# A Mamba stage on eight cores: the remainder of a bf16 split in PSUM, and a new order of calls

## The chip, the cores and the metric

The kernel runs on the 8 cores of one Trainium2 chip. Each core works on 4 of 32 images, and no core waits for another. The metric is the device time in microseconds of the slowest core. Engines: TensorE (PE, its weight loads PEld), VectorE (DVE), ScalarE (ACT), GpSimd (POOL) and SyncE (SP, which issues the DMAs). Each has its own queue of instructions and works through it in order; they meet at semaphores.

## The reference

A tower of a patch embedding and eight further blocks on 32 x 36 tokens of 192 channels. The change lies in one block, a stack of 16 Mamba layers:

```python
def mamba_layer(x, p):
    in_w, cw, cb, xp_w, dtw, dtb, a_log, dp, ow, nw = p
    h = rmsnorm(x, nw)
    xz = jnp.einsum('blh,ch->blc', h, in_w)
    u, z = jnp.split(xz, 2, axis=-1)
    u = jax.nn.silu(causal_conv(u, cw, cb))
    proj = jnp.einsum('bli,ci->blc', u, xp_w)
    dt_r, Bm, Cm = (proj[..., :R], proj[..., R:R + N], proj[..., R + N:])
    dt = jax.nn.softplus(jnp.einsum('blr,ir->bli', dt_r, dtw) + dtb)
    A = -jnp.exp(a_log)
    y = selective_scan(u, dt, A, Bm, Cm, dp)   # h = exp(dt A) h + dt u B; y = sum over N of h C, + u D
    y = y * jax.nn.silu(z)
    return x + jnp.einsum('bli,hi->blh', y, ow)
```

with 384 inner channels, N = 16 states, R = 48, a convolution of 4 taps, and a scan over the 36 tokens of each image.

## The kernel before, in words

`l3_mamba` (from L1313) runs 32 steps: 16 layers times 2 groups of 2 images (72 columns, W). Channels lie on partitions, the 384 inner channels in 3 chunks of 72 columns, so a tensor over all of them has 216 columns. The 16 states are 8 units of 2 states; a unit's tensor has 432 columns. Two halves of a layer alternate, so step s + 1 starts on its projections while step s is in its scan. The work of a step, with the engine:

- `square` (L1418, ScalarE), `mean` (L1426, TensorE), `root` (L1439 to L1444, ScalarE): 1 / rms. `u_proj` and `z_proj` (L1473, TensorE), `scale_u` (L1504) and `scale_x` (L1452, VectorE).
- `taps` (L1519, L1523, VectorE), 12 instructions of the convolution, in PSUM bank 0; `clip_u` (L1530, VectorE), `exp_u` (L1539 to L1543, ScalarE, three functions), `silu_u` (L1563, VectorE). The same for z: `clip_z` (L1536), `exp_z`, `silu_z` (L1571).
- `low_proj` (L1581), `bc_proj` (L1608), `dt_proj` (L1600), TensorE. `copy_low` (L1592, ScalarE) between. `exp_dt` (L1639 to L1648, ScalarE, four functions: abs, exp, half, log), `series_dt` (L1654) and `soften` (L1661, L1667, VectorE) make dt, `dt_u` (L1674) makes dt u.
- `split` (L1620 to L1628, VectorE): B and C, 96 partitions x 72 columns in PSUM, are split into three bf16 parts in four instructions: a cast to `first`, `rest` = made - first, a cast of `rest` to `second`, and the third part, written with the others to `parts`. The semaphores split1 to split4 count them.
- `fill` 0 to 5 (L1692, TensorE): products of `parts` with one-hot weights, which spread rows of B (even) and C (odd) over 128 partitions in PSUM; `copy_rows` 0 to 2 (L1705, ScalarE) copies the C rows to SBUF for GpSimd.
- Decays exp(dt A): units 0 to 3 by `decays` (L1720, ScalarE, 3 functions for a state), units 4 to 7 by `exponents` (L1733, GpSimd) and `unit_decays` (L1745, ScalarE).
- For each unit `drive` (L1762, VectorE, dt u B into one of two PSUM banks, so drive n waits for scan n - 2), `scan` (L1784, VectorE), `read_pool` (L1771, GpSimd, times C, in place in `hid`) and `sum_y` (L1805, TensorE, a sum over states in PSUM).
- `skip_y` (L1797, TensorE, waits for the gate of the step before), `gate` (L1817, VectorE, needs sum 7 and silu z), `out_proj` (L1828, TensorE), `add_out` (L1836, VectorE).
- `set_a` (L1849, L1851) and `fold_norm` (L1463), ScalarE, prepare the next layer's weights in every other step. `load_layer` (SP, L1294) waits for `add_out`.

The order of each engine is written out by hand in the last functions of the stage (L1861 to L1967), a loop over steps with calls for steps s - 1, s and s + 1; a call for a step that doesn't exist issues nothing. TensorE's is:

```python
for s in range(-1, STEPS + 1):
    fill(pe, s, 1); sum_y(pe, s - 1, 6); fill(pe, s, 2); sum_y(pe, s - 1, 7)
    skip_y(pe, s); out_proj(pe, s - 1); fill(pe, s, 3); sum_y(pe, s, 0)
    mean(pe, s + 1); fill(pe, s, 4); u_proj(pe, s + 1); sum_y(pe, s, 1)
    z_proj(pe, s + 1); sum_y(pe, s, 2); sum_y(pe, s, 3); fill(pe, s, 5); sum_y(pe, s, 4)
    low_proj(pe, s + 1); bc_proj(pe, s + 1); dt_proj(pe, s + 1); fill(pe, s + 1, 0); sum_y(pe, s, 5)
```

Of the kernel before, what the change touches and what calls it, by code (L numbers as in the profile page):

```python
# [87 lines left out]
def build(nc, a, out):  # L88
# [11 lines left out]
    with ctx:  # L100
# [1212 lines left out]
        def l3_mamba():  # L1313
# [15 lines left out]
            with ExitStack() as st:  # L1329
# [12 lines left out]
                rest = sb(st, "m_rest", [3 * BCR, W])  # L1342
# [167 lines left out]
                def taps(dve, s):  # L1510
                    if not there(s):
                        return
                    if s:
                        dve.wait_ge(sem["split2"], s)
# [97 lines left out]

                def split(dve, s):
# [8 lines left out]
                    dve.scalar_tensor_tensor(rest[:, :], first[:, :], rest_of[:, 0:1], made, ALU.mult, ALU.add).then_inc(sem["split2"], 1)  # L1622
                    dve.wait_ge(sem["split2"], s + 1)
                    dve.tensor_copy(second[:, :], rest[:, :]).then_inc(sem["split3"], 1)
# [3 lines left out]
                    dve.scalar_tensor_tensor(parts[:, s % 2, :], second[:, :], rest_of[:, 1:2], rest[:, :], ALU.mult,  # L1628
                                             ALU.add).then_inc(sem["split4"], 1)

# [222 lines left out]
                with nc.Block() as block:  # L1853
# [8 lines left out]
                    def _(pool):  # L1862
# [3 lines left out]
                        for s in range(-3, STEPS):  # L1866
                            read_pool(pool, s + 2, 3)
                            read_pool(pool, s + 2, 4)
                            exponents(pool, s + 2, 6)
                            exponents(pool, s + 2, 7)  # L1870
                            read_pool(pool, s + 2, 5)
                            read_pool(pool, s + 2, 6)
                            read_pool(pool, s + 2, 7)
                            exponents(pool, s + 3, 4)
                            read_pool(pool, s + 3, 0)
                            read_pool(pool, s + 3, 1)
                            exponents(pool, s + 3, 5)
                            read_pool(pool, s + 3, 2)
# [28 lines left out]
                    def _(act):  # L1907
# [3 lines left out]
                        for s in range(0, STEPS + 1):  # L1911
                            copy_rows(act, s - 1, 0)
                            decays(act, s - 1, 2)
# [4 lines left out]
                            unit_decays(act, s - 1, 4)  # L1918
                            decays(act, s - 1, 7)
                            square(act, s)  # L1920
                            copy_rows(act, s - 1, 1)
                            root(act, s)
                            unit_decays(act, s - 1, 5)
                            fold_norm_next(act, s)
                            exp_u(act, s)
                            unit_decays(act, s - 1, 6)
                            set_a_next(act, s)
                            copy_low(act, s)
                            unit_decays(act, s - 1, 7)
                            copy_rows(act, s - 1, 2)  # L1930
                            exp_dt(act, s)
                            exp_z(act, s)
                            decays(act, s, 0)
                            decays(act, s, 1)

                    @block.vector
                    def _(dve):
                        for s in range(-1, STEPS + 1):
                            add_out(dve, s - 1)
                            drive(dve, s, 4)  # L1940
                            scan(dve, s, 3)
                            scan(dve, s, 4)
                            drive(dve, s, 5)
                            scale_u(dve, s + 1)
                            scale_x(dve, s + 1)
                            taps(dve, s + 1)
                            clip_u(dve, s + 1)
                            drive(dve, s, 6)
                            scan(dve, s, 5)
                            silu_u(dve, s + 1)  # L1950
                            drive(dve, s, 7)
                            scan(dve, s, 6)
                            split(dve, s + 1)
                            clip_z(dve, s + 1)
# [8 lines left out]
                            drive(dve, s + 1, 2)  # L1963
                            gate(dve, s)
                            scan(dve, s + 1, 1)
                            scan(dve, s + 1, 2)
                            drive(dve, s + 1, 3)  # L1967

            with ExitStack() as st:
                fw = sb(st, "final_w", [CP, KC])  # L1970
# [208 lines left out]
```

## Time and profile before

| | |
|---|---|
| time, median of 3 runs | 983.28 us (982.63 to 988.53) |
| the profiled execution | 988.91 us; span of its slowest core, 7, 987.1 us |
| spans of the cores | 973.9 (core 6) to 987.1 us (core 7); core 3 981.1 |
| mean granted TensorE clock | 0.771 to 0.781 of full speed |
| busy share of core 7's span | PE 79%, PEld 69%, DVE 73%, ACT 56%, POOL 41% |
| gates on core 7 | 32, the first at 310.0, the last at 947.9 us |

The profile shows one execution on the slowest core, and the traces of the other cores beside it. "Granted clock" is the share of TensorE's full 2.4 GHz that it was given; it has two levels, 1.00 and 0.50 (2.4 and 1.2 GHz), so a mean over a stretch says how much of it had which. Two instructions of one engine overlap a little, so the cost of one in a full queue is the distance between two starts, not its duration.

### The profile page before, as it was taken

To read this page: it belongs to the slowest core of one execution; us is meant where nothing else is said; L and a number is where in the kernel's file an instruction comes from. 1 tells how busy PE (TensorE), PEld (TensorE's weight loads), DVE (VectorE), ACT (ScalarE), POOL (GpSimd) and SP (SyncE) were. 2 spreads that over 40 slices of the span, in tenths; PEclk is the share of its full clock that TensorE was granted. 3 is DMA by queue.
4 is the path that set the end of the run, shared out by engine and by line. 5 is a ranking of instruction groups with operands and counts; after the bars stand their busy time and mean duration, and the time that the engine had idled before them with its cause. 6 is when DMAs were issued, how large, how long until landed. Compare 5 with 4: busy or idle time off the path is not lost. (4 is left out here: it accounts for less than half of the span.)

```text
span 987.1 us, 17006 instructions; the slowest of 8 cores (973.9 to 987.1 us)
## 1 busy us (share of the span) xinstructions
PE 783.6 (79%) x5386; PEld 679.2 (69%) x5386; DVE 719.7 (73%) x1709; ACT 551.6 (56%) x1722; POOL 402.5 (41%) x409
## 2 busy tenths in 40 slices
PE   3856768767678987888888888888888888888856
PEld 3645657657667766877777777777777767777745
DVE  1363324231177899799999999999999999999931
ACT  2132232223355668476677866778757786677721
POOL 1000000010034455466655666556655566555630
PEclk9856857665657799678887788878978797887865
DMA  7203223300000101020110101201101011000010
GB/s 180 87 1 112 67 58 100 101 1 1 1 0 1 58 2 58 1 58 6 55 59 1 58 13 47 59 2 58 35 25 59 1 59 31 29 1 1 1 35 5
DMA packets 17265, 37.67 MB, mean 38 GB/s; under 512 B 4407, under 2 KB 11088, under 8 KB 16952
## 3 DMA queue, kind: packets, MB, share of 16 engines
q1 hardware_dynamic: 17176, 36.59, 13.1%
q8 instruction: 43, 0.70, 0.3%
q14 instruction: 46, 0.38, 0.1%
HBM read 36.47 MB, written 0.11 MB: 37 GB/s over the span
## 5 line engine op out<-in xcount | busy, mean ns | idle before, releaser
L1771 POOL TENSOR_TENSOR m_hid<-m_hid,m_rows 128x432 f32<-128x432 f32 x256 | 279.8, 1098 | 272.7 <-DVE m_hid L1784 212.5
L1805 PE MATMUL ps<-m_hid,ident 128*128 128x216 f32 x1024 | 308.9, 441 | 2.2 <-POOL m_hid L1771 2.0
L1784 DVE TENSOR_TENSOR_SCAN m_hid<-m_decay,ps 128x432 f32<-128x432 f32 x256 | 261.2, 1041 | 0.9 <-ACT m_decay L1720 0.6
L1805 PEld LDWEIGHTS ps<-m_hid,ident 128*128 128x128 f32 x1024 | 220.7, 239 | 8.2 <-POOL m_hid L1771 3.9
L1720 ACT ACTIVATE m_decay<-m_dt,m_a_neg 128x70 f32<-128x70 f32 x768 | 196.8, 340 | 0.0
L1762 DVE TENSOR_TENSOR ps<-m_dtu,ps 128x432 f32<-128x432 f32 x256 | 150.8, 601 | 1.1
L1733 POOL TENSOR_TENSOR m_exponent<-m_dt,m_a_neg 128x432 f32<-128x432 f32 x128 | 116.4, 919 | 18.4 <-DVE m_dt L1667 18.4
L1692 PE MATMUL ps<-m_parts,m_pick 96*128 96x72 bf16 x1024 | 81.3, 225 | 45.4 <-DVE m_parts L1628 35.2
L1692 PEld LDWEIGHTS ps<-m_parts,m_pick 96*128 96x128 bf16 x1024 | 68.5, 118 | 68.1 <-DVE m_parts L1628 39.6
L1539 ACT ACTIVATE m_eu<-m_eu 128x216 f32<-128x216 f32 x32 | 12.3, 383 | 110.1 <-DVE m_eu L1530 110.1
L1745 ACT ACTIVATE m_decay<-m_exponent 128x420 f32<-128x420 f32 x128 | 69.0, 539 | 4.4 <-POOL m_exponent L1733 4.3
L267 POOL MEMSET at_v<- 72x408 f32 x3 | 1.3, 434 | 147.1 <-SPq L258 84.4
L1473 PEld LDWEIGHTS ps<-m_hn,m_w_in 96*128 96x128 f32 x384 | 50.7, 209 | 15.0 <-issue 14.9
L1519 DVE SCALAR_TENSOR_TENSOR ps<-m_us,m_w_mid,ps 128x70 f32<-128x70 f32 (+2 forms) x288 | 59.1, 282 | 0.0
L1473 PE MATMUL ps<-m_hn,m_w_in 96*128 96x72 f32 x384 | 53.7, 295 | 6.2 <-DVE m_hn L1452 6.2
L1473 PE MATMUL ps<-xn,m_w_in 96*128 96x72 f32 x384 | 54.2, 296 | 0.0
L1797 PEld LDWEIGHTS ps<-m_u,m_diag_d 128*128 128x128 f32 x192 | 26.7, 210 | 39.0 <-issue 39.0
L1473 PEld LDWEIGHTS ps<-xn,m_w_in 96*128 96x128 f32 x384 | 50.4, 209 | 0.0
L1797 PE MATMUL ps<-m_u,m_diag_d 128*128 128x72 f32 x192 | 30.7, 301 | 24.5 <-DVE m_yz L1817 24.5
L1705 ACT ACTIVATE m_rows<-ps 128x432 f32<-128x432 f32 (+1 forms) x96 | 44.9, 468 | 0.0
L1828 PE MATMUL ps<-m_yz,m_w_scan 128*96 128x72 f32 x384 | 43.6, 271 | 0.5 <-DVE m_yz L1817 0.5
L1828 PEld LDWEIGHTS ps<-m_yz,m_w_scan 128*96 128x96 f32 x384 | 40.8, 186 | 1.1 <-DVE m_yz L1817 1.1
(279 smaller groups left out, 1158.9 us busy)
## 6 DMA issues: line engine op xcount, KB each, us to landing
m_w_in<-in_m_w_in SPq DMA_DIRECT2D x16, 576.0 KB
m_w_scan<-in_m_w_scan SPq DMA_DIRECT2D x16, 313.5 KB
m_w_mid<-in_m_w_mid SPq DMA_DIRECT2D x16, 223.5 KB
m_diag_d<-in_m_diag_d SPq DMA_DIRECT2D x16, 192.0 KB
moe_w<-in_moe_w SPq DMA_DIRECT2D x2, 1344.0 KB, 10.0
f_w<-in_f_w SPq DMA_DIRECT2D x4, 576.0 KB, 5.3
m_w_dt<-in_m_w_dt SPq DMA_DIRECT2D x16, 73.5 KB
f_w<-in_f_w SPq DMA_DIRECT2D x2, 384.0 KB
```

What stands on the lines that cost most here:

```text
L1473: last = pe.matmul(place, w_in[:, slot(s), k, first_col:first_col + 128], source[:, k, :], start=k == 0, stop=k == KC - 1)
L1519: dve.scalar_tensor_tensor(o, images(us[:, j, :])[:, :, :N - back], conv_w(s, j, 3 - back), o, ALU.mult, ALU.add).then_inc(sem["tapped"], 1)
L1692: last = pe.matmul(ps[:, row_bank(s, f), at * W:(at + 1) * W], pick[:, place, :], parts[:, s % 2, :], start=True, stop=True)
L1720: last = act.activation(images(decay[:, s % 2, n, j, :])[:, :, 1:], images(dt[:, s % 2, j, :])[:, :, 1:], ACT.Exp, scale=a_neg[:, slot(s), ...
L1733: engine.tensor_tensor(exponent_of(unit), every_state(dt[:, s % 2, :, :]), scales, ALU.mult).then_inc(sem["exponents_made"], 1)
L1745: act.activation(unit_of(decay, s, unit).rearrange(every_image, t=N)[:, :, 1:], exponent_of(unit).rearrange(every_image, t=N)[:, :, 1:], A ...
L1762: dve.tensor_tensor(driven(unit).rearrange("p (n j t) -> p n j t", n=STATES_PER_UNIT, j=JC), every_state(dtu[:, s % 2, :, :]), row_of_dve( ...
L1771: pool.tensor_tensor(mine, mine, spread(rows[:, s % 2, unit, :]), ALU.mult).then_inc(sem["pool_read"], 1)
L1784: dve.tensor_tensor_scan(unit_of(hid, s, unit).rearrange("p n j t -> p (n j t)"), unit_of(decay, s, unit).rearrange("p n j t -> p (n j t)" ...
L1797: pe.matmul(chunk(Y_BANK, j), diag_d[:, slot(s), j, :], u_of(s)[:, j, :], start=j == 0, stop=False, skip_group_check=True)
L1805: last = pe.matmul(ps[:, Y_BANK, :JW], ident[:, :], hid[:, s % 2, n, :, :].rearrange("p j t -> p (j t)"), start=False, stop=unit == SUM_OR ...
L1828: last = pe.matmul(ps[:CP, OUT_BANK, m * W:(m + 1) * W], w_scan[:, slot(s), j, ST + 1 + m * CP:ST + 1 + (m + 1) * CP], yz[:, j, :], start= ...
```

## The change

`rest` moves from an SBUF tile to columns 288 to 359 of PSUM bank 0, the bank of the convolution. The taps wait for split4 of the step before instead of split2. The calls of GpSimd, ScalarE and VectorE are in another order; TensorE's and SP's aren't changed.

```diff
--- before.py
+++ after.py
@@ -1339,7 +1339,6 @@
                 zs = sb(st, "m_zs", [128, 2, JC, W])
                 low = sb(st, "m_low", [DR + 1, W])
                 first = sb(st, "m_first", [3 * BCR, W], BF16)
-                rest = sb(st, "m_rest", [3 * BCR, W])
                 second = sb(st, "m_second", [3 * BCR, W], BF16)
                 parts = sb(st, "m_parts", [3 * BCR, 2, W], BF16)
                 size = sb(st, "m_size", [128, JW])
@@ -1511,7 +1510,7 @@
                     if not there(s):
                         return
                     if s:
-                        dve.wait_ge(sem["split2"], s)
+                        dve.wait_ge(sem["split4"], s)
                     for i, (j, back) in enumerate(TAP_ORDER):
                         if back:
                             dve.wait_ge(sem["tapped"], TAPS * s + TAP_ORDER.index((j, back - 1)) + 1)
@@ -1610,6 +1609,9 @@
                     last.then_inc(sem["bc_made"], 1)
 
 
+                def rest_at():
+                    return ps[:3 * BCR, CONV_BANK, JW + W:JW + 2 * W]
+
                 def split(dve, s):
                     if not there(s):
                         return
@@ -1619,15 +1621,14 @@
                         dve.wait_ge(sem["pick_got"], 32)
                     dve.tensor_copy(first[:, :], made).then_inc(sem["split1"], 1)
                     dve.wait_ge(sem["split1"], s + 1)
-                    dve.scalar_tensor_tensor(rest[:, :], first[:, :], rest_of[:, 0:1], made, ALU.mult, ALU.add).then_inc(sem["split2"], 1)
+                    dve.scalar_tensor_tensor(rest_at(), first[:, :], rest_of[:, 0:1], made, ALU.mult, ALU.add).then_inc(sem["split2"], 1)
                     dve.wait_ge(sem["split2"], s + 1)
-                    dve.tensor_copy(second[:, :], rest[:, :]).then_inc(sem["split3"], 1)
+                    dve.tensor_copy(second[:, :], rest_at()).then_inc(sem["split3"], 1)
                     dve.wait_ge(sem["split3"], s + 1)
                     if s >= 2:
                         dve.wait_ge(sem["filled"], FILLS * (s - 1))
-                    dve.scalar_tensor_tensor(parts[:, s % 2, :], second[:, :], rest_of[:, 1:2], rest[:, :], ALU.mult,
+                    dve.scalar_tensor_tensor(parts[:, s % 2, :], second[:, :], rest_of[:, 1:2], rest_at(), ALU.mult,
                                              ALU.add).then_inc(sem["split4"], 1)
-
 
                 def half_of():
                     return ps[:, DT_BANK, JW:2 * JW]
@@ -1863,19 +1864,19 @@
                         starts = decay[:, :, :, :, :].rearrange("p s n j (b t) -> p (s n j b) t", t=N)[:, :, 0:1]
                         pool.memset(starts, 0.0)
                         pool.memset(low[:, :], 1.0).then_inc(sem["cleared"], 1)
-                        for s in range(-3, STEPS):
-                            read_pool(pool, s + 2, 3)
-                            read_pool(pool, s + 2, 4)
+                        for s in range(-2, STEPS):
+                            read_pool(pool, s + 1, 2)
+                            read_pool(pool, s + 1, 3)
+                            read_pool(pool, s + 1, 4)
+                            read_pool(pool, s + 1, 5)
+                            read_pool(pool, s + 1, 6)
+                            read_pool(pool, s + 1, 7)
+                            read_pool(pool, s + 2, 0)
+                            read_pool(pool, s + 2, 1)
+                            exponents(pool, s + 2, 4)
+                            exponents(pool, s + 2, 5)
                             exponents(pool, s + 2, 6)
                             exponents(pool, s + 2, 7)
-                            read_pool(pool, s + 2, 5)
-                            read_pool(pool, s + 2, 6)
-                            read_pool(pool, s + 2, 7)
-                            exponents(pool, s + 3, 4)
-                            read_pool(pool, s + 3, 0)
-                            read_pool(pool, s + 3, 1)
-                            exponents(pool, s + 3, 5)
-                            read_pool(pool, s + 3, 2)
 
                     @block.tensor
                     def _(pe):
@@ -1908,50 +1909,54 @@
                         act.preload_act_table_set(LOG_EXP_TABLES)
                         fold_norm(act, 0)
                         set_a(act, 0)
-                        for s in range(0, STEPS + 1):
+                        for s in range(0, STEPS + 2):
+                            set_a_next(act, s - 1)
+                            fold_norm_next(act, s - 1)
+                            exp_u(act, s - 1)
+                            exp_z(act, s - 1)
+                            copy_low(act, s - 1)
+                            copy_rows(act, s - 2, 2)
+                            unit_decays(act, s - 2, 7)
+                            exp_dt(act, s - 1)
+                            decays(act, s - 1, 0)
                             copy_rows(act, s - 1, 0)
+                            decays(act, s - 1, 1)
                             decays(act, s - 1, 2)
                             decays(act, s - 1, 3)
                             decays(act, s - 1, 4)
                             decays(act, s - 1, 5)
                             decays(act, s - 1, 6)
-                            unit_decays(act, s - 1, 4)
                             decays(act, s - 1, 7)
                             square(act, s)
                             copy_rows(act, s - 1, 1)
+                            unit_decays(act, s - 1, 4)
+                            unit_decays(act, s - 1, 5)
                             root(act, s)
-                            unit_decays(act, s - 1, 5)
-                            fold_norm_next(act, s)
-                            exp_u(act, s)
                             unit_decays(act, s - 1, 6)
-                            set_a_next(act, s)
-                            copy_low(act, s)
-                            unit_decays(act, s - 1, 7)
-                            copy_rows(act, s - 1, 2)
-                            exp_dt(act, s)
-                            exp_z(act, s)
-                            decays(act, s, 0)
-                            decays(act, s, 1)
 
                     @block.vector
                     def _(dve):
                         for s in range(-1, STEPS + 1):
+                            drive(dve, s, 2)
+                            scan(dve, s, 1)
+                            scan(dve, s, 2)
                             add_out(dve, s - 1)
+                            drive(dve, s, 3)
                             drive(dve, s, 4)
                             scan(dve, s, 3)
                             scan(dve, s, 4)
-                            drive(dve, s, 5)
                             scale_u(dve, s + 1)
                             scale_x(dve, s + 1)
                             taps(dve, s + 1)
+                            drive(dve, s, 5)
                             clip_u(dve, s + 1)
-                            drive(dve, s, 6)
+                            clip_z(dve, s + 1)
                             scan(dve, s, 5)
                             silu_u(dve, s + 1)
-                            drive(dve, s, 7)
+                            drive(dve, s, 6)
                             scan(dve, s, 6)
                             split(dve, s + 1)
-                            clip_z(dve, s + 1)
+                            drive(dve, s, 7)
                             series_dt(dve, s + 1)
                             soften(dve, s + 1)
                             scan(dve, s, 7)
@@ -1960,11 +1965,7 @@
                             drive(dve, s + 1, 0)
                             drive(dve, s + 1, 1)
                             scan(dve, s + 1, 0)
-                            drive(dve, s + 1, 2)
                             gate(dve, s)
-                            scan(dve, s + 1, 1)
-                            scan(dve, s + 1, 2)
-                            drive(dve, s + 1, 3)
 
             with ExitStack() as st:
                 fw = sb(st, "final_w", [CP, KC])
```

## Rows read from the trace of the kernel before

**Rows 1.** Windows, core 3, gates: us, busy PE PEld DVE ACT POOL, PEclk

```profile
560.73:581.15 20.42, 17.89 (x128) 15.38 (x128) 19.62 (x44) 13.65 (x47) 12.20 (x13) 0.83 0.01 2
581.15:600.93 19.78, 16.55 (x128) 14.41 (x128) 19.53 (x44) 15.04 (x48) 11.59 (x13) 0.90 0.24 73
600.93:620.70 19.77, 16.70 (x128) 14.37 (x128) 19.53 (x45) 13.65 (x47) 12.20 (x13) 0.91 0.01 2
620.70:640.72 20.02, 17.03 (x128) 14.38 (x128) 19.62 (x45) 15.93 (x52) 12.47 (x13) 0.89 0.23 71
640.72:663.13 22.41, 20.09 (x128) 17.81 (x128) 19.83 (x45) 14.05 (x49) 12.62 (x13) 0.73 0.01 1
```

**Rows 2.** Windows of core 7, gate to gate, two neighbouring steps

```profile
376.16:395.93 19.77, 15.20 (x128) 13.14 (x128) 19.53 (x45) 15.67 (x51) 12.21 (x13) 1.00 0.25 73
395.93:422.37 26.44, 22.71 (x128) 20.86 (x128) 19.88 (x45) 13.64 (x47) 12.21 (x13) 0.68 0.00 1
```

**Rows 3.** Two casts of the split: one source line, then one group by form

```profile
L1624 DVE CAST m_second<-m_rest x32: 194/896/1132, 279.0 to 927.6; 96x72 bf16<-96x72 f32 x32
...
L1620 DVE CAST m_first<-ps 96x72 bf16<-96x72 f32 x29 | 5.9, 203 | 2.8 <-PE ps L1608 2.8
```

**Rows 4.** Timeline, VectorE, core 7, one step: start, us, engine, line

```profile
579.77 0.90 DVE L1624 CAST m_second<-m_rest 96x72 bf16<-96x72 f32 x1
580.70 0.29 DVE L1628 SCALAR_TENSOR_TENSOR m_parts<-m_second,m_rest_of,m_rest 96x72 bf16<-96x72 bf16 x1
580.91 0.37 DVE L1536 TENSOR_SCALAR m_ez<-ps 128x216 f32<-128x216 f32 x1
581.20 0.38 DVE L1654 TENSOR_TENSOR ps<-ps,m_ed 128x216 f32<-128x216 f32 x1
...
582.33 1.04 DVE L1784 TENSOR_TENSOR_SCAN m_hid<-m_decay,ps 128x432 f32<-128x432 f32 x1
583.29 0.36 DVE L1674 TENSOR_TENSOR m_dtu<-m_dt,m_u 128x216 f32<-128x216 f32 x1
...
583.85 1.12 DVE L1762 TENSOR_TENSOR ps<-m_dtu,ps 128x432 f32<-128x432 f32 x2
584.88 1.05 DVE L1784 TENSOR_TENSOR_SCAN m_hid<-m_decay,ps 128x432 f32<-128x432 f32 x1
585.96 0.61 DVE L1762 TENSOR_TENSOR ps<-m_dtu,ps 128x432 f32<-128x432 f32 x1
587.12 0.38 DVE L1817 TENSOR_TENSOR m_yz<-m_zs,ps 128x216 f32<-128x216 f32 x1 [0.55 <-PE ps L1805]
...
596.11 0.38 DVE L1530 TENSOR_SCALAR m_eu<-ps 128x216 f32<-128x216 f32 x1
```

**Rows 5.** Timeline, GpSimd, the same step

```profile
579.52 1.09 POOL L1771 TENSOR_TENSOR m_hid<-m_hid,m_rows 128x432 f32<-128x432 f32 x1 [0.74 <-ACT m_rows L1705]
583.52 1.10 POOL L1771 TENSOR_TENSOR m_hid<-m_hid,m_rows 128x432 f32<-128x432 f32 x1 [2.90 <-DVE m_hid L1784]
...
589.67 0.92 POOL L1733 TENSOR_TENSOR m_exponent<-m_dt,m_a_neg 128x432 f32<-128x432 f32 x1
```

**Rows 6.** Timeline, ScalarE, the same step

```profile
580.75 0.35 ACT L1647 ACTIVATE ps<-m_ed 128x216 f32<-128x216 f32 x1
...
591.23 0.32 ACT L1439 ACTIVATE m_lg<-ps,eps 128x72 f32<-128x72 f32 x1 [0.34 <-PE ps L1426]
...
596.53 0.38 ACT L1539 ACTIVATE m_eu<-m_eu 128x216 f32<-128x216 f32 x1 [2.44 <-DVE m_eu L1530]
...
597.36 0.38 ACT L1543 ACTIVATE m_eu<-m_eu 128x216 f32<-128x216 f32 x1
```

**Rows 7.** Timeline, TensorE, the same step

```profile
581.04 0.54 PE L1692 MATMUL ps<-m_parts,m_pick 96*128 96x72 bf16 x6 [1.13 <-DVE m_parts L1628]
...
596.69 0.97 PE L1805 MATMUL ps<-m_hid,ident 128*128 128x216 f32 x4
```

**Rows 8.** Timeline, VectorE, core 7, the step of 26.44 us

```profile
399.93 0.30 DVE L1836 TENSOR_TENSOR xn<-xn,ps 96x144 f32<-96x144 f32 x1 [1.21 <-PE ps L1828]
```

## The prediction

> **What bounds the kernel now.** I read first the stretch that the diff touches, the 32 steps of the Mamba stage, cut from gate to gate with the busy time of every engine. Core 3 first, which spans 981.1 us, near the median of the cores; five steps in a row, a pattern that comes again through the stage [rows 1]: 20.42, 19.78, 19.77, 20.02 and 22.41 us, in all 102.40, so 20.48 each. VectorE is busy 19.5 to 19.8 us in every one of them, TensorE 16.6 to 20.1, ScalarE and GpSimd far less. So VectorE sets the short steps (19.53 busy of 19.78), and what makes the others longer isn't VectorE's work, which is the same. It is the granted clock: 0.90 in the short steps, 0.83 in the 20.42 one, 0.73 in the 22.41 one. Core 7, the slowest, shows the two ends [rows 2]: 19.77 us with the clock at 1.00 throughout, and the next step 26.44 with 0.68. That one step is why core 7 ends 6 us behind core 3.
>
> Then the order of VectorE in one 20.42 us step [rows 4]. Two things stand out. The second cast of the split takes 0.90 us, from 579.77 to 580.67, although it has 72 columns; and before the gate VectorE sits idle 0.55 us for TensorE.
>
> **The cast.** The cast `m_second<-m_rest` takes 194 ns at least, 896 in the median and 1132 at most, while the cast of the same shape from PSUM has a mean of 203 [rows 3]. In the step shown GpSimd works on `m_hid` from 579.52 for 1.09 us, to 580.61 [rows 5], and the cast ends just behind it: it waits for GpSimd. The change reads `rest` from PSUM, so I price the cast as the other one from PSUM: start to start 0.24 in place of 0.93 (579.77 to 580.70), so 0.69 saved per step. Bounds: 0 (it still waits) and 0.93. That `rest` is written to PSUM I price at nothing: the taps write PSUM all the time, and no one else uses these columns. The taps' new wait (split4 of the step before) is satisfied half a step earlier by VectorE's own order: nothing.
>
> The Trainium skill, SBUF — State Buffer, section Who interferes with whom, says the same as this row: a cast with both sides in SBUF may use the port pair shared with GpSimd, and whoever has it holds it for the whole instruction. Against the change stands VectorE: DVE Perf Modes, section Why PSUM operands drop a tier: an fp32 source in PSUM loses the double rate. By that rule the cast would lose what it now has with GpSimd idle, and the rows bound that loss at 203 minus 194, so 9 ns; it doesn't change the sum.
>
> **VectorE's new order.** I lay it out from slots, start to start: a scan 0.96 (582.33 to 583.29), a drive 0.52 (two in 583.85 to 584.88), an operation on 216 columns 0.29 (580.91 to 581.20), and 0.12 more where an instruction needs the one just ahead of it (scan0 then drive2: 584.88 to 585.96, 1.08 in place of 0.96) [rows 4]. The set of instructions is unchanged. The gate comes right behind scan 0, which it doesn't need: 0.12 saved. A drive now stands between the last tap and `clip_u`: 0.12 saved. Scan 6 comes right behind the drive 6 that feeds it: 0.12 lost. Sum with the cast: 0.81 less, so a step without any wait is 19.77 - 0.81 = 18.96 us.
>
> **Waits that come up.** They take back most of this.
> - `series_dt` needs ScalarE's half (starts 580.75, and with it takes till some 581.10 [rows 6]) and now starts at 581.20, so its slack is 0.10. Against `silu_u` it moves up by 0.69 (cast) + 0.12 - 0.12 - 0.23 (drive 7 in place of `clip_z`, 0.52 - 0.29) - 0.12 (scan 6) = 0.34. ScalarE's chain hangs on TensorE's dt product, which hangs on `silu_u`, and can't follow. Wait: 0.34 - 0.10, with the hand-over some 0.27. Here the copy of `low` lies behind `exp_z` now, but that fills a gap in which ScalarE waits anyhow. `copy_rows` 2 and unit 7 only change places.
> - `silu_u` needs `exp_u`. Clip at 596.11, first exponential 596.53, the third starts 597.36 and takes 0.38, so 1.63 after the clip [rows 4, 6], some 1.67 with the hand-over. VectorE now has only `clip_z` and scan 5 between: 0.29 + 0.29 + 0.96 = 1.54. Wait: 0.12.
> - `scale_u` needs `root`, which stands behind units 4 and 5 now, which need their exponents from GpSimd, and these all stand behind its read 1. From the gate: gate and drive 2, scan 1 starts at 0.82; GpSimd's read starts 1.19 behind a scan's start (582.33 to 583.52) and takes 1.10, two exponents of 0.92 [rows 5]: 4.95. ScalarE then has unit 5 and two functions of 0.3 each, so 6.1. VectorE is there after the gate, three drives, four scans and `add_out`: 0.30 + 1.55 + 3.84 + 0.21 = 5.9. Wait: about 0.17. If GpSimd were slower by x, x comes on top. Scan 4, at 4.9, needs unit 4, done at some 4.6: covered by 0.3.
> - Reads 2 to 4 start after four exponents, so read 4 ends about 9.9 behind the gate. TensorE's sum 4 stands at 596.69 now, 9.57 behind it [rows 4, 7], and would start 0.3 later; the low product comes some 11.4 behind, so nothing is paid. `fill` 5 waits for drive 5, which is now behind the taps, at 9.5: it too fits in front of sum 4. `set_a` and `fold_norm` move to where ScalarE waits for `clip_u`. SP's weight loads follow `add_out`, which is 2.7 behind the gate as before. TensorE's order isn't touched.
>
> Sum of the waits 0.56 (bounds 0 and 1.1, twice that), so a short step is 18.96 + 0.56 = **19.5 us** instead of 19.77.
>
> **The gate.** Where the clock is low, TensorE runs without a gap from 581.04 [rows 7] (behind the split, start 580.70) up to the gate at 587.12: 6.42 from split4 to gate, by TensorE alone. VectorE needs 5.66 for its part now (0.21 + 0.52 + 0.27 wait + 0.41 + 0.42 + 0.30 + 0.96 + 0.56 + 1.03 + 0.96 + rounding). So VectorE idles 0.76 here instead of 0.55: moving drive 2 behind the gate took its filler away. That step is 19.5 + 0.8 = 20.3 (20.42 now). The 20.02 step becomes 19.9. In the 22.41 step the low clock lasts past the gate: `add_out` then sits idle 1.21 [rows 8], and still would; I get 22.1. The cycle 20.3, 19.5, 19.5, 19.9, 22.1 gives 101.3 / 5 = 20.26, 0.22 less than now: 31 steps x 0.22 = 7 us.
>
> But the place of the low stretch wanders through the steps [rows 1]: each short step lets it come later against the gate, until it lies across gate and out product, and the long step throws it back. Steps that are shorter by 0.3 get there sooner. With one short step less in the cycle: (20.3 + 19.5 + 19.9 + 22.1) / 4 = 20.45, a gain of 1 us in all. I take the middle, 4 us.
>
> The sum against the profiled execution: it took 988.9 us for a span of 987.1 on core 7, whose 26.44 us step isn't in every run; core 3 spans 981.1, plus the same 1.8 gives 982.9, which is the median of the runs shown, 983.3. 983.3 - 4 = **979 us**. Its own range is 973 to 987.
>
> **Rivals.**
> - *The waits don't appear* (ScalarE and GpSimd have more slack than I count). For it: GpSimd idles 8 us of each step. Against it: the slack of 0.10 is read off rows. Then 0.56 more comes off each step: 31 x 0.78 = 24, 959 us.
> - *The clock stays up.* The cast's wait is also idle time of TensorE (1.13 before the fill [rows 7]); the change cuts it to some 0.55, and the low level begins there. If it didn't fall any more, every step would be 19.5: 31 x 0.96 = 30, 953 us. Against it: TensorE gets new idle time ahead of sum 7 and the gate. The Trainium skill, TensorE: Matmul & The Clock Gate, section What's actually happening, says that the low clock is the default and activity lifts it; by that alone denser work would help.
> - *Slower: the low clock lands on gate and out product, and stays.* Core 7 shows the price: after a step with the clock at 1.00, 26.44 us, 6.67 over its neighbour [rows 2]. Now this is one step of 31, on one core. For it: short steps push the low stretch that way faster, and with read 7 and ScalarE's rows late, TensorE has, laid out from the same slots, some 1.1, 0.7 and 0.7 us of idle time in the 4 us around the gate. From two such steps more on the slowest core on it eats every gain (979 + 13 = 992); three give 999.
> - *The cast still waits.* Then there is 0.69 more on VectorE, 0.27 of it in place of the wait at `series_dt`: 31 x 0.42 = 13 on top, 992 at most, some 988 as the gate's idle time takes a part. Against it: all casts from PSUM show 203 [rows 3].
>
> **How the numbers follow.** Forecast 0.43, waits absent 0.19, clock up 0.09, low clock on the gate 0.25, cast still waits 0.04. Faster by over 1% (below 973.5) takes the two fast rivals and the forecast's edge: 0.31. Slower by over 1% (above 993) takes most of the fourth: 0.21. The rest, 0.48, is within 1%, which is about what a measurement of this kernel can tell from no change. The range is 957 to 1000: it holds the forecast, the absent waits and three steps of 26.4, and leaves out the clock that stays up, which goes below, and a worse count above.
>
> **What would show it.** Right: the cast at 0.20 in all steps; short steps of 19.5 with VectorE idle at `series_dt`, `silu_u` and `scale_u` for 0.56 in all; 0.76 idle before the gate where the clock is low; cycle mean 20.3 to 20.5. Wrong: short steps of 19.0 (no waits), a clock of 0.95 and more over the stage, or more steps over 24 us than one per core, with the clock low behind the gate.

## The result, and the profile after

| | before | after |
|---|---|---|
| time, median of 4 runs | 982.95 us | 998.33 us (998.17 to 999.7) |
| ratio | | 1.0134, 95% interval 1.0096 to 1.0172 |
| span of the slowest core | 987.1 us, core 7 | 997.9 us, core 0 |
| cores' spans | 973.9 to 987.1 | 980.8 to 997.9 |

The changed kernel is slower by 1.3%. The forecast was 979, and the time is that of the rival with the low clock on gate and out product (992, or 999 with three such steps more); that it meets the 999 so closely is partly luck, as the count of such steps below shows.

The page after, its first line and its shares of busy time; TensorE and VectorE are both busy for less long than before (783.6 and 719.7 us there), with the same instructions:

```profile
span 997.9 us, 17006 instructions; the slowest of 8 cores (980.8 to 997.9 us)
...
PE 772.2 (77%) x5386; PEld 669.7 (67%) x5386; DVE 704.1 (71%) x1709; ACT 554.3 (56%) x1722; POOL 401.1 (40%) x409
```

The cast, one source line, smallest / median / largest duration; it answers to [rows 3]:

```profile
L1626 DVE CAST m_second<-ps x32: 228/228/229, 277.9 to 939.5; 96x72 bf16<-96x72 f32 x32
```

It takes 228 ns each time. Nothing in it waits for GpSimd any more.

Six steps of core 0, from gate to gate, with the columns of [rows 1]:

```profile
307.88:327.46 19.58, 15.55 (x128) 13.11 (x128) 19.08 (x46) 13.81 (x48) 12.17 (x12) 1.00 0.00 1
327.46:347.04 19.58, 15.55 (x128) 13.10 (x128) 19.07 (x46) 15.82 (x52) 12.19 (x12) 1.00 0.24 74
347.04:368.92 21.88, 19.78 (x128) 17.45 (x128) 19.17 (x45) 13.68 (x48) 12.17 (x12) 0.77 0.00 1
368.92:388.49 19.57, 15.56 (x128) 13.11 (x128) 19.06 (x45) 15.83 (x52) 12.17 (x12) 1.00 0.24 74
388.49:408.06 19.57, 15.55 (x128) 13.11 (x128) 19.07 (x45) 13.80 (x48) 12.18 (x12) 1.00 0.00 1
408.06:433.87 25.81, 22.97 (x128) 20.97 (x128) 19.32 (x45) 15.74 (x52) 12.17 (x12) 0.67 0.19 56
```

VectorE is busy 19.06 to 19.32 us in each of these, 0.5 less than in [rows 1]. Four steps take 19.57 or 19.58 us with the clock at 1.00 throughout; before, only two steps of all cores have 1.00, both on core 7 (one is in [rows 2]), and the usual short step has 0.90. But each run of two ends in a step with 0.77 or 0.67, and it costs 21.88 or 25.81. Core 0 has seven steps over 24 us among its 31, and its mean step is (960.5 - 307.9) / 31 = 21.05 us; on core 3 of the kernel before it is (943.3 - 307.8) / 31 = 20.50, with one step over 24.

Over the eight cores there are 39 such steps after, 2 to 7 on a core and never the first of the stage. Before there are seven: the first step of the stage on six cores (26.55 to 26.59 us, core 3 among them), and the 26.44 of core 7 in [rows 2]. So the prediction's "one step of 31, on one core" is a misreading, and core 7 was not 6 us behind core 3 for that one step: it reached its first gate 2.2 us later (310.0 to 307.8), lost 2.4 between the first and the last gate and 1.3 behind it.

How VectorE goes through a short step there (timeline, columns as in [rows 4]):

```profile
392.41 1.99 DVE L1785 TENSOR_TENSOR_SCAN m_hid<-m_decay,ps 128x432 f32<-128x432 f32 x2
394.50 0.38 DVE L1503 TENSOR_TENSOR m_us<-ps,m_rs 128x216 f32<-128x216 f32 x1
...
398.64 1.04 DVE L1785 TENSOR_TENSOR_SCAN m_hid<-m_decay,ps 128x432 f32<-128x432 f32 x1
399.70 0.38 DVE L1562 TENSOR_TENSOR m_u<-m_eu,ps 128x216 f32<-128x216 f32 x1
400.00 0.60 DVE L1763 TENSOR_TENSOR ps<-m_dtu,ps 128x432 f32<-128x432 f32 x1
400.69 1.05 DVE L1785 TENSOR_TENSOR_SCAN m_hid<-m_decay,ps 128x432 f32<-128x432 f32 x1
...
402.23 0.23 DVE L1626 CAST m_second<-ps 96x72 bf16<-96x72 f32 x1
402.49 0.28 DVE L1630 SCALAR_TENSOR_TENSOR m_parts<-m_second,m_rest_of,ps 96x72 bf16<-96x72 bf16 x1
402.70 0.60 DVE L1763 TENSOR_TENSOR ps<-m_dtu,ps 128x432 f32<-128x432 f32 x1
403.41 0.39 DVE L1655 TENSOR_TENSOR ps<-ps,m_ed 128x216 f32<-128x216 f32 x1
...
408.06 0.35 DVE L1818 TENSOR_TENSOR m_yz<-m_zs,ps 128x216 f32<-128x216 f32 x1
```

The reader is to take the gaps from the starts. The second cast and the operation behind it start 0.26 apart (402.23 to 402.49; 0.93 in [rows 4]). `scale_u` starts 2.09 behind two scans that take 1.91, `silu_u` 1.06 behind a scan that takes 0.96, `series_dt` 0.71 behind a drive that takes 0.52: waits of 0.18, 0.10 and 0.19. Scan 6 starts 0.69 behind its drive, of which 0.17 is their dependency. The gate comes without any wait, at 408.06.

TensorE ahead of that gate, and behind it (the fill, sum 7, skip, out product):

```profile
402.84 0.37 PE L1693 MATMUL ps<-m_parts,m_pick 96*128 96x72 bf16 x6 [0.65 <-DVE m_parts L1630]
...
406.06 0.36 PE L1693 MATMUL ps<-m_parts,m_pick 96*128 96x72 bf16 x6 [1.04 <-ACT m_rows L1706]
406.88 1.00 PE L1806 MATMUL ps<-m_hid,ident 128*128 128x216 f32 x4 [0.46 <-POOL m_hid L1772]
408.56 1.52 PE L1798 MATMUL ps<-m_u,m_diag_d 128*128 128x72 f32 x6 [0.68 <-DVE m_yz L1818]
409.88 2.13 PE L1829 MATMUL ps<-m_yz,m_w_scan 128*96 128x72 f32 x12
```

It stands idle 1.04 us for ScalarE's rows, 0.46 for GpSimd's read 7, 0.68 for the gate: 2.18 us of the 3.5 between 405.0 and 408.56. Then the skip product takes 1.52 us where it takes 0.86 at full clock (at 388.99, one step earlier), so the clock is low. Windows of the same core show for how long:

```profile
408.50:425.30 16.80, 16.74 (x78) 16.19 (x79) 12.74 (x29) 9.55 (x29) 9.77 (x10) 0.50 0.30 86
```

16.8 us at 0.50, which is 1.2 GHz. VectorE waits three times in that step, and each time for TensorE:

```profile
412.05 0.30 DVE L1837 TENSOR_TENSOR xn<-xn,ps 96x144 f32<-96x144 f32 x1 [1.21 <-PE ps L1829]
...
417.62 0.38 DVE L1503 TENSOR_TENSOR m_us<-ps,m_rs 128x216 f32<-128x216 f32 x1 [2.34 <-PE ps L1472]
...
427.22 0.23 DVE L1622 CAST m_first<-ps 96x72 bf16<-96x72 f32 x1 [2.31 <-PE ps L1607]
```

1.21 at `add_out`, as in [rows 8], 2.34 at `scale_u`, 2.31 at the split: 5.86 of the 6.24 us by which the step is longer than its neighbour.

The long step of core 7 before [rows 2] has the same thing ahead of it, TensorE's idle times at the gate:

```profile
394.02 0.36 PE L1692 MATMUL ps<-m_parts,m_pick 96*128 96x72 bf16 x6 [1.34 <-ACT m_rows L1705]
...
396.45 0.89 PE L1797 MATMUL ps<-m_u,m_diag_d 128*128 128x72 f32 x3 [1.26 <-DVE m_yz L1817]
```

The idle times alone don't decide it. On core 0 after, TensorE waits 1.04, 0.47 and 0.68 us around the gate at 388.49 too, and that step takes 19.57 at 1.00; on core 7 before, the same 1.34 and 1.26 stand around the gate at 376.16, ahead of a step of 19.77. Added up from 4.0 us ahead of a gate to 1.5 behind its start (waits over 0.25 us), each of the 39 long steps after follows a gate with 1.9 us or more, but so do 111 shorter ones; before it is all seven long steps and two others.

A step with the low clock from the split to the gate, as that of [rows 4] was before, is seen on core 4, the window and its gate:

```profile
347.79:368.25 20.46, 18.05 (x128) 15.28 (x128) 19.18 (x44) 13.80 (x47) 12.19 (x13) 0.83 0.00 1
```

```profile
368.25 0.38 DVE L1818 TENSOR_TENSOR m_yz<-m_zs,ps 128x216 f32<-128x216 f32 x1 [0.78 <-PE ps L1806]
```

20.46 us, and 0.78 idle before the gate, where 0.76 was worked out.

### The profile page after: what moved, and what is told of

The parts are those of the page before. It is cut to its first block and busy times, and to the rows that moved or that the text cites. A ratio compares the mean times of both kernels' runs of the same rounds, so it can differ in the third digit from the quotient of the medians.

```text
span 997.9 us, 17006 instructions; the slowest of 8 cores (980.8 to 997.9 us)
## 1 busy us (share of the span) xinstructions
PE 772.2 (77%) x5386; PEld 669.7 (67%) x5386; DVE 704.1 (71%) x1709; ACT 554.3 (56%) x1722; POOL 401.1 (40%) x409
## 5 line engine op out<-in xcount | busy, mean ns | idle before, releaser
L1806 PE MATMUL ps<-m_hid,ident 128*128 128x216 f32 x1024 | 277.5, 405 | 16.7 <-POOL m_hid L1772 16.4
L1806 PEld LDWEIGHTS ps<-m_hid,ident 128*128 128x128 f32 x1024 | 199.5, 218 | 25.3 <-POOL m_hid L1772 21.7
L1693 PE MATMUL ps<-m_parts,m_pick 96*128 96x72 bf16 x1024 | 71.3, 207 | 53.3 <-ACT m_rows L1706 33.8
L1693 PEld LDWEIGHTS ps<-m_parts,m_pick 96*128 96x128 bf16 x1024 | 57.7, 107 | 79.7 <-issue 53.8
L1472 PEld LDWEIGHTS ps<-m_hn,m_w_in 96*128 96x128 f32 x384 | 57.6, 231 | 16.9 <-issue 16.5
L1472 PE MATMUL ps<-m_hn,m_w_in 96*128 96x72 f32 x384 | 59.4, 316 | 9.3 <-DVE m_hn L1451 9.3
L1472 PE MATMUL ps<-xn,m_w_in 96*128 96x72 f32 x384 | 60.6, 319 | 0.0
L1472 PEld LDWEIGHTS ps<-xn,m_w_in 96*128 96x128 f32 x384 | 56.7, 231 | 0.1
L1798 PE MATMUL ps<-m_u,m_diag_d 128*128 128x72 f32 x192 | 34.6, 329 | 20.8 <-DVE m_yz L1818 20.8
L1829 PEld LDWEIGHTS ps<-m_yz,m_w_scan 128*96 128x96 f32 x384 | 44.6, 201 | 0.8 <-DVE m_yz L1818 0.8
```

The costliest lines, as they stand in the source:

```text
L1472: last = pe.matmul(place, w_in[:, slot(s), k, first_col:first_col + 128], source[:, k, :], start=k == 0, stop=k == KC - 1)
L1693: last = pe.matmul(ps[:, row_bank(s, f), at * W:(at + 1) * W], pick[:, place, :], parts[:, s % 2, :], start=True, stop=True)
L1798: pe.matmul(chunk(Y_BANK, j), diag_d[:, slot(s), j, :], u_of(s)[:, j, :], start=j == 0, stop=False, skip_group_check=True)
L1806: last = pe.matmul(ps[:, Y_BANK, :JW], ident[:, :], hid[:, s % 2, n, :, :].rearrange("p j t -> p (j t)"), start=False, stop=unit == SUM_OR ...
L1829: last = pe.matmul(ps[:CP, OUT_BANK, m * W:(m + 1) * W], w_scan[:, slot(s), j, ST + 1 + m * CP:ST + 1 + (m + 1) * CP], yz[:, j, :], start= ...
```

## The experiments

All ratios are against the kernel before on the same chip. "Extra matmuls" below are fp32 products of `ident` with itself, 128 columns, added up in columns of the y bank which nobody reads; the computation is unchanged.

### The two halves of the change alone

`rest_alone` is the kernel before with

```diff
-                        dve.wait_ge(sem["split2"], s)
+                        dve.wait_ge(sem["split4"], s)
...
-                rest = sb(st, "m_rest", [3 * BCR, W])
+                def rest_at():
+                    return ps[:3 * BCR, CONV_BANK, JW + W:JW + 2 * W]
```

> The kernel before with nothing but the remainder in PSUM, old order of calls. If only VectorE's own work counted, the cast's 0.69 us would come off each of 31 steps: 983 - 21 = 962. My theory: series_dt has 0.10 of slack against ScalarE, so a short step only falls from 19.78 to some 19.7, and TensorE's idle time moves from before the fill to before sum 7, near the gate, so that the low clock falls on gate and out product and costs steps of 24 to 26 us: 985 to 1005. Rival, that it is the new order that costs: 981 to 984.

Measured: 1122.33 us, ratio 1.1404 (1.1347 to 1.1460). Windows of core 2, gate to gate, three steps:

```profile
334.25:361.23 26.98, 23.99 (x128) 21.57 (x128) 19.36 (x44) 15.51 (x51) 12.07 (x13) 0.63 0.19 54
361.23:388.21 26.98, 23.96 (x128) 21.54 (x128) 19.27 (x44) 13.46 (x47) 12.06 (x13) 0.63 0.00 1
388.21:409.72 21.51, 18.85 (x128) 16.82 (x128) 19.16 (x46) 15.64 (x51) 12.21 (x13) 0.80 0.22 67
```

VectorE's work has fallen to 19.2 to 19.4, and yet two of three steps take 27 us, at 0.63. TensorE around the gate at 361.23, ahead of a step of 26.98:

```profile
359.19 0.41 PE L1694 MATMUL ps<-m_parts,m_pick 96*128 96x72 bf16 x6 [2.01 <-ACT m_rows L1707]
...
361.76 1.53 PE L1799 MATMUL ps<-m_u,m_diag_d 128*128 128x72 f32 x6 [0.56 <-DVE m_yz L1819]
```

2.01 us idle for ScalarE's rows, in the old order behind `exp_z`: when the split comes 0.7 earlier, the fills and sums behind it are done earlier, and the idle time that lay before fill 0 now lies right ahead of the gate (before fill 0 it is 0.42 here, 1.13 in [rows 7]). That is the idle time that was expected, but it explains only part of the loss, which was far under-rated (985 to 1005): the same 2.01 and 0.58 stand around the gate at 388.21, ahead of the step of 21.51, and only 0.31 and 1.25 around that at 409.72, ahead of one of 26.7. Of the 165 steps over 24 us on the eight cores, 73 follow a gate with less than 1.9 us. That the whole loss is the clock's is shown further down, at full clock. That the new order alone is at fault is refuted: the cast does this without it.

`order_alone` is the changed kernel with

```diff
+                rest = sb(st, "m_rest", [3 * BCR, W])
...
-                    return ps[:3 * BCR, CONV_BANK, JW + W:JW + 2 * W]
+                    return rest[:, :]
```

> The changed kernel with the remainder back in SBUF, so the new order alone. The cast then waits for GpSimd again (0.9 us). My theory: short steps of 20.0 to 20.1 (19.57 + 0.69 less the wait at series_dt), TensorE's idle time before the fill is back to 1.2, so the low clock starts there in each step as before, and no step over 24 us: 980 to 990. Rival, that the order costs whatever the cast does: 1000 and more, with long steps as in the changed kernel.

Measured: 1025.53 us, ratio 1.0405 (1.0357 to 1.0453). The cast of this kernel, then four steps of core 0, then TensorE around the gate at 408.07:

```profile
L1627 DVE CAST m_second<-m_rest x32: 195/815/819, 278.9 to 963.5; 96x72 bf16<-96x72 f32 x32
```

```profile
344.57:365.22 20.65, 17.28 (x128) 14.20 (x128) 19.66 (x45) 14.45 (x50) 12.62 (x13) 0.89 0.00 1
365.22:388.09 22.87, 20.31 (x128) 17.80 (x128) 19.77 (x45) 16.05 (x52) 12.60 (x13) 0.72 0.21 63
388.09:408.07 19.98, 15.56 (x128) 13.11 (x128) 19.58 (x44) 12.92 (x44) 11.36 (x12) 1.00 0.00 1
408.07:433.94 25.87, 23.03 (x128) 21.03 (x128) 19.60 (x45) 15.74 (x52) 12.19 (x12) 0.67 0.19 56
```

```profile
406.07 0.36 PE L1694 MATMUL ps<-m_parts,m_pick 96*128 96x72 bf16 x6 [0.84 <-ACT m_rows L1707]
406.90 1.00 PE L1807 MATMUL ps<-m_hid,ident 128*128 128x216 f32 x4 [0.47 <-POOL m_hid L1773]
408.57 1.51 PE L1799 MATMUL ps<-m_u,m_diag_d 128*128 128x72 f32 x6 [0.68 <-DVE m_yz L1819]
```

The cast waits again (815 ns in the median). I expected the low clock at the split in each step, and it is there in some; but the step up to 408.07 has 1.00 all through, with 0.84 + 0.47 + 0.68 = 1.99 us idle around the gate, and 25.87 follows. So my theory is refuted and its rival held, with 1000 and more and five to seven long steps on each core: the new order brings them without the new cast, as the new cast does without the new order. Both halves are slower than the two together.

### Keeping TensorE busy

`busy_gate` adds six extra matmuls per step where TensorE waits ahead of the gate:

```diff
+                def keep_busy(pe, s, n):
+                    if there(s):
+                        for _ in range(n):
+                            pe.matmul(ps[:, Y_BANK, JW:JW + 128], ident[:, :], ident[:, :], start=False, stop=False, skip_group_check=True)
...
                             sum_y(pe, s - 1, 6)
+                            keep_busy(pe, s - 1, 4)
                             fill(pe, s, 2)
+                            keep_busy(pe, s - 1, 2)
                             sum_y(pe, s - 1, 7)
```

> The changed kernel with six more matmuls per step (128 columns, ident times ident into unused columns of the y bank, read by nobody) where TensorE waits for ScalarE's rows and for read 7, ahead of the gate. If the idle time before the gate brings the low clock, the steps of 25.8 vanish: what is left are steps of 19.6 and of 20.5, so 955 to 981. Rival, that the long steps come from something else than TensorE's idle time (GpSimd's late reads, the weight loads): 998 or more, since TensorE has more to do.

Measured: 978.14 us, ratio 0.9917 (0.9888 to 0.9946). No step of any core is over 22.3 us. Two steps of core 1:

```profile
345.80:365.37 19.57, 16.91 (x140) 14.60 (x140) 19.07 (x45) 13.79 (x48) 12.17 (x12) 1.00 0.00 1
365.37:385.94 20.57, 18.20 (x140) 15.92 (x140) 19.15 (x45) 16.82 (x56) 12.95 (x13) 0.92 0.25 70
```

Those of 19.57 pass into some of 20.5, with the low clock at the split. VectorE then waits for TensorE only at the gate, 0.92 us of the 1.00 by which the step is longer.

`busy_all` adds, to these six, five more:

```diff
                             sum_y(pe, s, 4)
+                            keep_busy(pe, s, 3)
                             low_proj(pe, s + 1)
                             bc_proj(pe, s + 1)
                             dt_proj(pe, s + 1)
+                            keep_busy(pe, s, 2)
                             fill(pe, s + 1, 0)
```

> As busy_gate, and five more such matmuls per step ahead of the low product and ahead of fill 0. If idle time is what lowers the clock in every case, the clock stays at 1.00 through nearly the whole stage and all steps are 19.6: 983 - 31 x 0.9 = 955. Rival: as for busy_gate, 998 or more; between them, if only the gate's idle time matters, the same as busy_gate.

Measured: 954.82 us, ratio 0.9688 (0.9648 to 0.9728). One step of core 5, and 450 us of the stage:

```profile
308.39:327.96 19.57, 18.21 (x150) 15.94 (x150) 19.07 (x46) 13.80 (x48) 12.17 (x12) 1.00 0.00 1
400.00:850.00 450.00, 418.34 (x3448) 365.90 (x3446) 438.10 (x1012) 341.30 (x1105) 280.22 (x276) 1.00 0.12 36
```

The clock is at 1.00 for all of it, and the steps are those of the changed kernel's short ones. TensorE has 150 matmul instructions in a step instead of 128 and the kernel takes 43.5 us less than the changed one.

`busy_split` has the five without the six.

> The changed kernel with only the five extra matmuls ahead of the low product and fill 0, the six ahead of the gate left out. If the idle time around the gate is what brings the steps of 25.8, they stay: 990 to 1005. Rival, that any more work of TensorE's keeps the clock up, wherever it lies: 955 to 978, as with the other two sets.

Measured: 1001.95 us, ratio 1.0167 (1.0121 to 1.0212). Two steps of core 1:

```profile
419.89:440.44 20.55, 18.21 (x138) 16.11 (x138) 19.22 (x46) 15.72 (x52) 12.19 (x12) 0.92 0.24 71
440.44:466.99 26.55, 24.18 (x138) 22.35 (x138) 19.27 (x45) 13.72 (x48) 12.16 (x12) 0.68 0.00 1
```

The long steps stay: 32 over 24 us on the eight cores, where the changed kernel has 39 and `busy_gate` none. So it isn't more work of TensorE's as such (five products here, six in `busy_gate`): it has to lie in the idle time ahead of the gate.

### What the parts are worth at full clock

The same eleven extra matmuls in the other three kernels take the clock out of the comparison. The runs were made on several chips, so each ratio is to the kernel before on its own chip. Expected:

> The kernel before with the same eleven matmuls per step as busy_all. My theory: its short step is 19.77, and that is then every step: 0.20 more than busy_all, so 954.8 + 31 x 0.20 = 961. Rival, that the matmuls help only the changed kernel: 975 to 984.

> The remainder in PSUM in the old order (rest_alone, 1122 us), with the eleven matmuls. My theory: all of rest_alone's loss is the clock, and VectorE's own gain from the cast is cut to 0.10 a step by the wait at series_dt: steps of 19.67, 958. Rival, that the cast's 0.69 us is won in full: 961 - 21 = 940. Rival, that the move costs by itself: over 984.

> The new order with the remainder in SBUF (order_alone, 1025 us), with the eleven matmuls. Its short step was 19.98, so all steps 19.98: 954.8 + 31 x 0.41 = 967. Then the order alone costs VectorE 0.2 a step and the remainder in PSUM gains 0.4 in it. Rival, that the order costs something beside the clock: over 975.

One step of each, from gate to gate, in this order:

```profile
328.98:348.76 19.78, 17.86 (x150) 16.02 (x150) 19.54 (x46) 15.68 (x51) 12.23 (x13) 1.00 0.24 73
```

```profile
331.51:351.23 19.72, 17.63 (x150) 15.97 (x150) 18.95 (x45) 15.63 (x51) 12.21 (x13) 1.00 0.24 74
```

```profile
328.84:348.80 19.96, 18.17 (x150) 15.93 (x150) 19.56 (x46) 15.83 (x52) 12.19 (x12) 1.00 0.25 73
```

| kernel | alone | with eleven extra matmuls | ratio of the latter | step |
|---|---|---|---|---|
| before | 982.95 | 956.46 | 0.9705 (0.9652 to 0.9759) | 19.78 |
| `rest_alone` | 1122.33 | 956.82 | 0.9707 (0.9659 to 0.9756) | 19.72 |
| `order_alone` | 1025.53 | 964.72 | 0.9788 (0.9743 to 0.9834) | 19.96 |
| the change | 998.33 | 954.82 | 0.9688 (0.9648 to 0.9728) | 19.57 |

All four have 1.00 in their steps. The cast gives 0.06 a step in the old order and 0.39 in the new one; the order costs 0.18 with the old cast and gives 0.15 with the new. Neither is worth 0.69, and each needs the other. In time, the change gives nothing that can be told from no change here (0.9688 beside 0.9705, with intervals that overlap): 30 steps x 0.21 make 6.3 us, and 2.6 to 4.3 of them go at the end of the stage. There the last interval between gates is 13.8 us in `before_busy` and 16.4 to 18.1 in `busy_all`. That end was in no expectation, and so `before_busy` came 4.5 us below the 961 expected of it.

### One more wait, and the end

`busy_root` is `busy_all` with

```diff
+                            root(act, s)
                             unit_decays(act, s - 1, 5)
-                            root(act, s)
                             unit_decays(act, s - 1, 6)
```

> busy_all with root ahead of unit_decays 5 on ScalarE. If the idle time before scale_u (0.14) is the wait for exponents of unit 5, it goes, and steps are 19.43: 950.5. If scale_u waits for u_proj instead, no change: 954.8.

Measured: 947.06 us, ratio 0.9609 (0.9563 to 0.9655), which only just overlaps with that of `busy_all`. A step, and VectorE at `scale_u`:

```profile
328.95:348.31 19.36, 18.31 (x150) 15.98 (x150) 18.96 (x45) 15.84 (x52) 12.20 (x12) 1.00 0.26 75
```

```profile
352.23 1.99 DVE L1785 TENSOR_TENSOR_SCAN m_hid<-m_decay,ps 128x432 f32<-128x432 f32 x2
354.14 0.35 DVE L1503 TENSOR_TENSOR m_us<-ps,m_rs 128x216 f32<-128x216 f32 x1
```

`scale_u` now starts 1.91 behind two scans instead of 2.09: the wait was that for `root`, and not for `u_proj`. The step is 19.36, 0.21 less, where 0.14 was expected.

`busy_tail` leaves the extra matmuls out of the last step:

```diff
-                    if there(s):
+                    if there(s) and there(s + 1):
                         for _ in range(n):
```

> busy_root without the extra matmuls in the last step, where no next step covers them and TensorE runs at the low clock: there six or more of them lie on the path to the last gate at 0.3 to 0.45 us each. From 947.1 down by 2 to 3: 944.5. Rival, that the longer last interval (17.9 us against 15.1 in the changed kernel without them) is the new order's alone: 947.

Measured: 946.88 us, ratio 0.9609 (0.9563 to 0.9654). The last gate of core 5 in `busy_root`, then here:

```profile
908.61 0.38 DVE L1823 TENSOR_TENSOR m_yz<-m_zs,ps 128x216 f32<-128x216 f32 x1 [4.87 <-PE ps L1811]
```

```profile
907.35 0.38 DVE L1823 TENSOR_TENSOR m_yz<-m_zs,ps 128x216 f32<-128x216 f32 x1 [2.43 <-PE ps L1811]
```

VectorE's idle time before it falls from 4.87 to 2.43, and the last interval between gates from 18.0 to 15.6 us, but the time is that of `busy_root` within its spread (944.6 to 947.8 beside 945.6 to 949.3). The expected 2 to 3 us are in the trace, which refutes the rival there, and can't be told in the time. Both are faster than the kernel before and the changed one, `busy_tail` by 3.9%.

## Why the prediction was wrong, step by step

- *The cast*: 0.69 saved, by a successor 0.24 later. Measured 0.26, so 0.67. Right. The Trainium skill, SBUF — State Buffer, section Who interferes with whom, says that a cast between SBUF tiles may take the port pair it shares with GpSimd, and that whoever comes second is blocked; the trace agrees, with 815 ns in the median in `order_alone` against 228 from PSUM.
- *VectorE's order without waits*, 18.96, and *the waits*, 0.27 + 0.12 + 0.17 = 0.56. Measured 0.19 + 0.10 + 0.18 = 0.47, with scan 6's dependency at 0.17 instead of 0.12 and the cast 0.02 longer. The short step is 19.57 for a forecast of 19.5. Right, and `busy_root` shows one of the waits to have the cause that was named.
- *The gate at low clock*: 0.76 idle and a step of 20.3 forecast, 0.78 and 20.46 measured. Right but for 0.16 of the step.
- *The clock's place*: this is the step that failed. I had seen that short steps let the low stretch come later against the gate, and then took it that the long step would still be one of 22.1, with one short step less in the cycle, so a mean of 20.26 to 20.45 and a gain of 1 to 7 us. In its place the low clock set in at the gate itself, for 16.8 us, and the step is 25.8: core 0 repeats two steps of 19.57 and one of 21.88 or 25.81, a mean of 21.05 over the stage. What I under-rated stood in my own list as the slower rival: idle times of 1.1, 0.7 and 0.7 us in the 4 us around the gate were forecast, and 1.04, 0.46 and 0.68 measured. It was priced (6.67 a step; 6.24 measured) and given 0.25. Its count was off: seven such steps on core 0 against two on core 7 before, five more where three more were to give 999. Five at 6.24 are 31 us, but the other steps are shorter than before: from the first to the last gate core 0 took 652.6 us against 637.9 on core 7 before, 14.7 more. So the 998 measured is no proof of the rival's count. That six cores began the stage with such a step before, which the change took away, the prediction didn't see. I looked at how much of TensorE's idle time went at the split, not at what the rest of it added up to where it lay.
- *The end of the stage* wasn't in the sum at all. The last interval between gates is 14.9 us on core 0 against 14.0 on core 3 before (960.5 - 945.6, 943.3 - 929.3): 1 us lost. It is the new order's: 14.5 to 15.1 in `order_alone`, 13.8 to 14.1 in `rest_alone`. That the exponents now stand behind the reads may be why; no run tried it.
- *The rivals*: "the waits don't appear" and "the cast still waits" are refuted by the rows. "The clock stays up" didn't come by itself, but `busy_all` shows that it can be had, and gives 954.8 where 953 was worked out. The Trainium skill, TensorE: Matmul & The Clock Gate, section What's actually happening, says that activity lifts the clock; the trace agrees, with 1.00 over 450 us.

What the extra matmuls show is that the long steps of the changed kernel need TensorE's idle time ahead of the gate: filled, they go; idle time elsewhere filled, they stay. They don't show that it is enough. Why a gate with 2.2 us of it is followed by a low clock (408.06 on core 0), and the gate before with the same 2.2 us (388.49) isn't, was not tried and stays open.

## What to carry to other kernels

Where the trace shows steps of several lengths with the same busy time on the engine that bounds them, a saving on that engine is first a change of the other engines' idle time: lay out where TensorE's idle time goes before pricing the saving, and add up what lies close together. If the clock is what makes the steps differ, fill TensorE's waits with products that nobody reads, in the idle time and not behind it, and compare the versions at full clock; here that is worth 27 to 165 us, while the orders of calls compared at full clock lie 18 us apart at most (964.7 to 947.1). A transfer of work between two engines is worth only the slack of the next wait: the cast's 0.67 us gave 0.06 with the order left alone.

## What was not expected of the hardware

- Twenty-two more matmul instructions in a step of 128 made four kernels faster by 3.0 to 14.9% (the kernel before, 0.9705; `rest_alone`, 0.9707 / 1.1404).
- Once the clock fell at the gate, it stayed at 0.50 for 16.8 us, though TensorE was busy for 16.74 of them.
- The second cast of the split from PSUM takes 228 ns, the first, of the same shape and also from PSUM, 202 or 203 in the median and 230 at most; both read and write the same types. The first takes over 0.215 us only where VectorE stood idle ahead of it, as at 427.22 above: 9 of 32 times on core 0, and all nine. The second waits for the instruction right ahead of it each time, which may be why it always takes 228; no run tried it.
